# A recurrent scan on one core: another order of TensorE's groups in a chunk, and a ring of running sums twice as long

**Profile.** The page is one execution under the profiler, slowest core; times in us unless marked ns, Lnnn a source line. Parts: engine busy times, 40 slices in busy tenths (PEclk is TensorE's granted clock), DMA queues, the critical chain, the costliest instruction groups (busy, mean ns, idle before and its releaser), DMA issues. The chain is left out here.

```text
span 3234.3 us, 127310 instructions
## 1 busy us (share of the span) xinstructions
PE 2192.6 (68%) x49112; PEld 1617.7 (50%) x49112; DVE 2751.5 (85%) x10608; ACT 1331.9 (41%) x4829; POOL 1108.9 (34%) x1329
## 2 busy tenths in 40 slices
PE   0000000277777759999999999999999999656689
PEld 0000000144444447777776776777777677423379
DVE  8799999888888868888888888888888888699966
ACT  0300200045555535555455555555555555334355
POOL 0000000068888843333333333333333333244300
PEclk9999999999999965555555555555555555566789
DMA  4000000123333322222222222222222222223212
GB/s 164 0 0 0 0 0 0 53 102 133 133 133 132 129 82 46 46 46 43 46 46 46 46 45 46 43 46 46 46 46 46 45 46 46 72 96 109 68 64 102
DMA packets 379976, 197.15 MB, mean 61 GB/s; under 512 B 260016, under 2 KB 349368, under 8 KB 378296
## 3 DMA queue, kind: packets, MB, share of 16 engines
q1 hardware_dynamic: 369400, 189.38, 20.6%
q10 hardware_dynamic: 10048, 0.43, 0.2%
HBM read 98.14 MB, written 91.52 MB: 59 GB/s over the span
## 5 line engine op out<-in xcount | busy, mean ns | idle before, releaser
L1009 POOL TENSOR_TENSOR scan_lhs<-scan_raw_sb,scan_pair_mask 128x128 f32<-128x128 f32 x392 | 170.4, 455 | 1015.6 <-ACT scan_raw_sb L1048 1015.6
L1071 ACT ACTIVATE scan_sc_root<-scan_st 128x1 f32<-128x1 f32 x784 | 159.0, 203 | 624.2 <-DVE scan_st L1275 619.9
L1149 PE MATMUL scan_z_ps<-scan_grad,scan_lhs_scaled 32*32 32x32 f32 x6264 | 301.9, 246 | 117.6 <-DVE scan_grad L1292 96.2
L1001 POOL TENSOR_SCALAR scan_kq_blocks<-scan_kq_compact,constants 128x256 f32<-128x256 f32 x392 | 356.6, 926 | 9.4 <-DMA scan_kq_compact<-dram_kq_features 9.4
L728 PE MATMUL ps_qk<-constants,proj_w_nat 128*128 128x128 f32 x8 | 2.2, 434 | 510.0 <-DMA proj_b_row<-in_ttt_b_dram 510.0
L1155 PE MATMUL scan_w_ps<-scan_grad,scan_lhs_scaled 32*64 32x32 f32 x6264 | 341.8, 300 | 0.0
L424 DVE SCALAR_TENSOR_TENSOR pool<-pool,limits 128x12768 f32<-128x12768 f32 (+2 forms) x24 | 322.1, 13421 | 12.5 <-ACT pool L409 11.7
L1081 ACT ACTIVATE scan_lhs_scaled<-scan_lhs,scan_sc_rq 128x128 f32<-128x128 f32 x784 | 315.1, 402 | 16.6 <-DVE scan_sc_rq L1280 8.2
L1149 PEld LDWEIGHTS scan_z_ps<-scan_grad,scan_lhs_scaled 32*32 32x32 f32 x6264 | 190.9, 140 | 250.2 <-DVE scan_grad L1292 239.1
L1273 DVE CUSTOM_DVE_ANT_0 scan_sc_y<-scan_z_ps,scan_g_lr 128x32 f32<-128x32 f32 x784 | 149.9, 191 | 174.2 <-PE scan_z_ps L1149 155.9
L1155 PEld LDWEIGHTS scan_w_ps<-scan_grad,scan_lhs_scaled 32*64 32x64 f32 x6264 | 237.2, 199 | 50.2
(11 more groups left out here) (283 smaller groups left out, 5717.9 us busy)
## 6 DMA issues: line engine op xcount, KB each, us to landing
dram_scan_rows<-proj_row SPq DMA_DIRECT2D x98, 272.0 KB, 2.1
scan_rows<-dram_scan_rows SPq DMA_DIRECT2D x784, 34.0 KB, 2.0
dram_kq_features<-proj_kqT SPq DMA_DIRECT2D x98, 256.0 KB, 2.1
scan_kq_compact<-dram_kq_features SPq DMA_DIRECT2D x196, 128.0 KB, 2.4
image<-in_x_dram SPq DMA_DIRECT2D x8, 1568.0 KB, 19.9
dram_q_tokens<-proj_qk_rotated SPq DMA_DIRECT2D x98, 128.0 KB, 1.7
dram_scan_outputs<-scan_zbar SPq DMA_DIRECT2D x784, 16.0 KB, 1.6
fin_z<-dram_scan_outputs SPq DMA_DIRECT2D x14, 896.0 KB, 5.0
```

Source lines behind the costliest of these rows:

```text
L1001: nc.gpsimd.tensor_scalar(kqE[:, p, :, :, j // 2, j % 2, :], kqc[:, j // 2, :, p * CH:(p + 1) * CH, :], k.chan_head[:, j % 2:j % 2 + 1], N ...
L1149: last = nc.tensor.matmul(out[rows_of(r)], pairs[rows_of(r)], grads[rows_of(r)], start=False, stop=True)
```

**Starting point.**

| | before |
|---|---|
| time, median of 3 runs | 3235.26 us (3231.2 to 3238.64) |
| time of the profiled execution | 3236.11 us |
| its span | 3234.3 us |
| TensorE busy | 2192.6 us (68%) |
| VectorE busy | 2751.5 us (85%) |
| ScalarE busy | 1331.9 us (41%) |
| GpSimd busy | 1108.9 us (34%) |
| granted TensorE clock, mean | 0.712 |
| granted TensorE clock, 1400 to 1600 us | 0.50 |

**Reference program.**

```python
def step(carry, inp):
    W1c, b1c = carry
    xq, xk, xv, et = inp
    Z1 = xk @ W1c + b1c
    grad = _ln_l2_bwd(Z1, xv - xk, g, bb)
    Attn1 = jnp.tril(xq @ xk.swapaxes(-1, -2))
    b1_bar = b1c - jnp.tril(et) @ grad
    Z1_bar = xq @ W1c - et * Attn1 @ grad + b1_bar
    last_eta = et[..., -1, :, None]
    W1n = W1c - (last_eta * xk).swapaxes(-1, -2) @ grad
    b1n = b1c - (last_eta * grad).sum(-2, keepdims=True)
    return ((W1n, b1n), xq + _ln(Z1_bar, g, bb, EPS_IN))
```

**Change tried.** TensorE's order in a chunk becomes: z, causal pairs, state update, b, one matmul of the outputs' bias, queries, products, keys. The bias of half a tile is thus added in four chunks, one pair of heads in each: the first half of a tile in its chunks 4 to 7, the second half in chunks 0 to 3 of the next tile. As the running sums are read for longer, their ring has 16 places in place of 8. ScalarE's copies of outputs move from chunks 2 and 6 to chunks 3 and 7, and its key rows from chunks 3 and 4 to 4 and 5. The causal pairs now open a PSUM bank (`start`), and not the queries.

```diff
-        gsum = sb("grad_sum", [P, CH, HD])
+        gsum = sb("grad_sum", [P, 2 * CH, HD])
...
-                        if n == 2 and T > 0:
+                        if n == 3 and T > 0:
                             zbar_out(T - 1, 1 - p, 1)
-                        if n == 6:
+                        if n == 7:
                             zbar_out(T, p, 0)
-                        if n in (3, 4) and T < TILES - 1:
-                            key_rows(T + 1, 1 - p, n - 3)
+                        if n in (4, 5) and T < TILES - 1:
+                            key_rows(T + 1, 1 - p, n - 4)
...
+                def add_b_to_outputs(r, p, half):
+                    at = p * CH + half * HALF
+                    last = nc.tensor.matmul(zb_ps[half][rows_of(r), 0:HALF * HD], k.pair_ones[rows_of(r)],
+                                            gsum[rows_of(r), at:at + HALF, :].rearrange("p n d -> p (n d)"),
                                             start=False, stop=True, skip_group_check=True)
-
-                def end_half(half, part):
-                    for r in (0, 1) if part == 0 else (2, 3):
-                        last = add_b_to_outputs(r, half)
-                    if part == 1:
+                    if r == PAIRS - 1:
                         last.then_inc(zbar_done, 1)
...
+                        pe.wait_ge(grad_ready, c + 1)
+                        pe.wait_ge(lhs_ready, c + 1)
                         if not end:
-                            pe.wait_ge(grad_ready, c + 1)
-                            pe.wait_ge(lhs_ready, c + 1)
                             through_z(z_of(n + 1), lhs_s[:, n % 2, 0:PW], grad[:, n % 2, :]).then_inc(z_ready, 1)
+                        if n % HALF == 0 and T > 0:
+                            pe.wait_ge(zb_ready, 2 * T if n else 2 * T - 1)
+                        through_zbar(p, n)
+                        if not end:
                             state_update(p, n).then_inc(w_updated, 1)
-                        if n % HALF == 0 and (T > 0 or n > 0):
-                            pe.wait_ge(zb_ready, 2 * T if n else 2 * T - 1) if 2 * T > 0 else None
-                        else:
-                            pe.wait_ge(grad_ready, c + 1)
-                            pe.wait_ge(lhs_ready, c + 1)
+                        if c < TILES * CH - 2:
+                            pe.wait_ge(sum_ready, c + 1)
+                            add_b(z_of(n), p * CH + n + 1)
+                        if T > 0 or n >= HALF:
+                            add_b_to_outputs(n % HALF, p if n >= HALF else 1 - p, 1 - n // HALF)
+                        products_here = n >= HALF and T < TILES - 1
+                        if products_here and n == CH - 1 and p == 1:
+                            mean_sum()
+                        if end:
                             pe.wait_ge(w_copied, c + 1)
                         queries_base(p, n, n % 2)
-                        through_zbar(p, n)
-                        if c < TILES * CH - 2:
-                            pe.wait_ge(sum_ready, c + 1)
-                            add_b(z_of(n), (n + 1) % CH)
...
-                        if n % HALF < 2 and not (T == 0 and n < HALF):
-                            end_half(1 - n // HALF, n % HALF)
...
-                            nc.vector.scalar_tensor_tensor(out=gsum[:, (n + 1) % CH, :], in0=grad[:, n % 2, :],
-                                                           scalar=rate_s[:], in1=gmean[:] if even else gsum[:, n, :],
+                            nc.vector.scalar_tensor_tensor(out=gsum[:, (p * CH + n + 1) % (2 * CH), :], in0=grad[:, n % 2, :],
+                                                           scalar=rate_s[:], in1=gmean[:] if even else gsum[:, p * CH + n, :],
```

More of the change, by code:

```diff
@@ L1119, in add_b @@
                     for r in range(PAIRS):
[L1120 to L1125, removed]
+                        nc.tensor.matmul(out[rows_of(r)], k.pair_ones[rows_of(r)], gsum[rows_of(r), w % (2 * CH), :], start=True, stop=False)
+                def add_b_to_outputs(r, p, half):
+                    at = p * CH + half * HALF
+                    last = nc.tensor.matmul(zb_ps[half][rows_of(r), 0:HALF * HD], k.pair_ones[rows_of(r)],
+                                            gsum[rows_of(r), at:at + HALF, :].rearrange("p n d -> p (n d)"),
                                             start=False, stop=True, skip_group_check=True)
-                def end_half(half, part):
-                    for r in (0, 1) if part == 0 else (2, 3):
-                        last = add_b_to_outputs(r, half)
-                    if part == 1:
+                    if r == PAIRS - 1:
                         last.then_inc(zbar_done, 1)
@@ L1144, in queries_base @@
                         nc.tensor.matmul(zbar(n)[rows_of(r)], kqE[half, p, r // 2, n, 1].rearrange("p h t -> p (h t)"),
-                                         wsb[half, w, r // 2, :], start=(n % HALF == 0), stop=False, skip_group_check=True)
+                                         wsb[half, w, r // 2, :], start=False, stop=False, skip_group_check=True)
                 def through_z(out, pairs, grads):
@@ L1162, in through_zbar @@
                         last = nc.tensor.matmul(zbar(n)[rows_of(r)], lhs_s[rows_of(r), n % 2, PW:2 * PW], grad[rows_of(r), n % 2, :],
-                                                start=False, stop=False, skip_group_check=True)
+                                                start=(n % HALF == 0), stop=False, skip_group_check=True)
                     last.then_inc(zbar_added, 1)
@@ L1196, in tile @@
                         end = c == TILES * CH - 1
+                        pe.wait_ge(grad_ready, c + 1)
+                        pe.wait_ge(lhs_ready, c + 1)
                         if not end:
-                            pe.wait_ge(grad_ready, c + 1)
-                            pe.wait_ge(lhs_ready, c + 1)
                             through_z(z_of(n + 1), lhs_s[:, n % 2, 0:PW], grad[:, n % 2, :]).then_inc(z_ready, 1)
+                        if n % HALF == 0 and T > 0:
+                            pe.wait_ge(zb_ready, 2 * T if n else 2 * T - 1)
+                        through_zbar(p, n)
+                        if not end:
                             state_update(p, n).then_inc(w_updated, 1)
-                        if n % HALF == 0 and (T > 0 or n > 0):
-                            pe.wait_ge(zb_ready, 2 * T if n else 2 * T - 1) if 2 * T > 0 else None
-                        else:
-                            pe.wait_ge(grad_ready, c + 1)
-                            pe.wait_ge(lhs_ready, c + 1)
+                        if c < TILES * CH - 2:
[7 more added lines that the diff above has]
+                        if end:
                             pe.wait_ge(w_copied, c + 1)
                         queries_base(p, n, n % 2)
-                        through_zbar(p, n)
-                        if c < TILES * CH - 2:
-                            pe.wait_ge(sum_ready, c + 1)
-                            add_b(z_of(n), (n + 1) % CH)
-                        if n >= HALF and T < TILES - 1:
+                        if products_here:
                             first = 2 * (n - HALF)
@@ L1222, in tile @@
                             last = products(T + 1, 1 - p, first + 1)
-                            if n == CH - 1 and p == 1:
-                                pe.wait_ge(sum_ready, c + 1)
-                                last = mean_sum()
                             if n % 2 == 1:
@@ L1230, in tile @@
                             keys_base(z_of(n), *here(n + 2), (n + 1) % 2)
-                        if n % HALF < 2 and not (T == 0 and n < HALF):
-                            end_half(1 - n // HALF, n % HALF)
                 over_tiles(tile)
-                for part in range(2):
-                    end_half(1, part)
+                for r in range(PAIRS):
+                    add_b_to_outputs(r, 1, 1)
             @block.vector
```

**Predicted.** The scan was taken as bound by a loop over 784 chunks: z on TensorE, VectorE's chain to the gradient, and ScalarE's root within it. A 215 us loss less 25 us gave about +190 us: 3425 us, range 3365 to 3465.

**After the run.** The kernel now needs 4.0% more time.

The changed kernel takes 3363.5 us (median of 4 runs, 3360.79 to 3365.18), beside 3234.8 us for the kernel before in 4 runs: a ratio of 1.0399, 95% interval 1.0382 to 1.0415. It is 128.7 us slower. The prediction had the direction, but its figure was 3425 us and its range began at 3365.

The account below looks back on a forecast made before the run.

Parts of the forecast that it names:

- The copy waits for a bias of its own chunk, and the next root behind it: In chunks 3 and 7 ScalarE waits for that chunk's last bias matmul before copying outputs; the next root stands behind.
- The wait adds 1.0 to 1.3 us, taken as 1.1: Root 1.8 to 2.1 us after z, before 0.78, in chunks 3 and 7: 195 times about 1.1 is 215 us.
- 25 us come back, as the bias no longer comes in lumps of two matmuls that push z back: On TensorE, spreading the bias eases two-matmul lumps delaying the next z: 0.25 us a tile, 25 us over 98 tiles.
- The net of 190 us: Over the whole kernel: 215 us lost to the wait, 25 us given back, so about 190 us slower.
- The way to the other side, that the copy's wait is hidden: Bias ends before the next chunk's statistics, so only the smoothing is left: about 3205 us; chance of faster 0.05.

**Why the prediction was right in its direction and wrong in its size.**

The changed kernel took 3363.5 us beside 3234.8 us; the prediction had 3425 us, with a range from 3365. The main cause of the loss of 129 us is a wait of ScalarE. It works in order and copies finished outputs in chunks 3 and 7; the change let TensorE issue the last bias matmul of these outputs in the same chunk, about 0.9 us after z. ScalarE stood idle, 1.94 us in the median, until that matmul ended, and the root that VectorE needs for the next gradient stood behind the copy. The periods of chunks 3 and 7, from one root to the next, grew from 2.09 to 3.01 and from 1.96 to 2.91 us, 1.87 us a tile or 183 us over 98 tiles. The other six chunks got 0.55 us a tile, or 54 us, shorter. The difference is the 129 us measured.

Three runs bear out the cause. With ScalarE's copies and the last bias matmul a chunk apart, and the DMA queue's loads put ahead of its stores, the kernel took 3241.2 us in place of 3363.5. With the bias matmul moved to right behind z, the copies left where they were, it took 3251.4 us. ScalarE's copies moved to chunks 3 and 7 without TensorE's changes took 3231.4 us beside 3235.8 us, so their place alone costs nothing. The queue's reordering alone, on the changed kernel, brought 3.7 us. With the copies a chunk later and the queue left as it was, the kernel took 3332.5 us; there a late load held up the products (67.0 us of waits between 1400 and 2700 us, 19.7 in the changed kernel).

Step by step:

- *The copy waits for a bias of its own chunk, and the next root behind it.* Right; it holds in both chunks and sets the sign.
- *The wait adds 1.0 to 1.3 us, taken as 1.1.* Mis-sized. The root moved from 0.78 to 1.69 us after z, so 0.91 us, 195 times (two chunks in each of 98 tiles, less one) or 177 us, against the 215 us in the sum. The pieces came in at the low end or under it: the bias started 0.88 us after z (0.95 to 1.17 forecast), lasted 0.61 us (0.63), and the copy held the root back 0.16 us. Most of that is one step of the path to the bias: the sum had 0.27 us from the start of z to the next group, a distance read in the old order, where the state update follows with another size of tile. The causal pairs, with the same size of tile as z, start after 0.13. Behind them came 0.24 (0.27 at most forecast), 0.36 (0.36) and, for b, 0.15 (0.27 at most).
- *25 us come back, as the bias no longer comes in lumps of two matmuls that push z back.* Mis-sized: 54 us came back. What the step named was there and near its price: VectorE's waits for z in chunks 5 and 6, behind the lumps, fell from 0.41 and 0.36 us to 0.24 and 0.25, so 0.29 us a tile or 29 us. The sum had nothing for the rest. Of it 0.18 us a tile lie in chunk 2, where VectorE's instructions with two inputs in SBUF, stretched where they meet GpSimd's, took 1.19 us in place of 1.46. Nor was it the spreading that this needed: the new order of the groups with the bias left in its lumps gained 56 us by itself (3179.4 us beside 3235.8), and the same two waits fell to 0.26 and 0.22 us. What the spreading gives in the old order was not run.
- *The net of 190 us.* It is 129, 183 us more in chunks 3 and 7 and 54 less in the others. Both terms erred to the slow side, which put 3363.5 us 1.5 us below the range's lower end of 3365.
- *The way to the other side, that the copy's wait is hidden.* It did not come about: VectorE waited 176.0 us for the root over the whole kernel, where the kernel before had 1.7 us of idle time at that instruction.

On the neighbours the Trainium skill has a rule, in "TensorEngine Tiling (Array Packing)", section "Key Properties": changing the tiling mode, and not just the tile, drains TensorE. The traces agree in kind: 0.12 to 0.14 us between group starts where the tile size stays, 0.24 to 0.26 where it changes, behind groups of four matmuls with 32 columns. From z to the bias of a chunk with products it is 1.57 us in the new order without the spreading, in place of 1.73, with one change of size less.

**What to carry to other kernels.**

Before an operation is moved later on one engine, look at who waits for it on an engine that works in order, and what stands behind that wait: here a copy that nobody needed soon held back a square root that everybody needed. A cure has to be followed the same way: the copies moved a chunk later held back the stores, the load behind them in the queue and the products, and 31 us came where 155 to 185 had been expected. And when groups with the same size of tile can be put side by side, price each group from its neighbour, by the distances between starts in the trace.

**What the runs showed of the hardware.**

**How soon a group starts goes with the tile size of the group before it.** The order of the groups alone, with no work taken out, gave 56 us of 3236 (ratio 0.9824), about half of it as shorter waits of VectorE for z (0.33 of 0.62 us a tile). The distances between starts, 0.12 to 0.14 us where the size stays and 0.24 to 0.26 where it changes, fit this; no run changed a tile size by itself.

**Some of VectorE's instructions with two inputs in SBUF stretch beside GpSimd.** In the kernel before, GpSimd spreads the keys and queries from 2009.68 for 3.62 us, and works from 2013.91 for 0.63 us more. GpSimd's and VectorE's timelines of the kernel before:

```profile
2009.68 3.62 POOL L1001 TENSOR_SCALAR scan_kq_blocks<-scan_kq_compact,constants 128x256 f32<-128x256 f32 x4
2013.91 0.63 POOL L994 TENSOR_TENSOR scan_g_lr<-scan_g,scan_rows 128x256 f32<-128x256 f32 x1 [0.62 <-DMA scan_rows<-dram_scan_rows]
```

```profile
2013.34 0.19 DVE L1273 CUSTOM_DVE_ANT_0 scan_sc_y<-scan_z_ps,scan_g_lr 128x32 f32<-128x32 f32 x1 [0.17 <-PE scan_z_ps L1149]
2013.96 0.63 DVE L1285 SCALAR_TENSOR_TENSOR scan_sc_m<-scan_rows,scan_sc_root,scan_sc_yc 128x32 f32<-128x32 f32 x1
2014.62 0.25 DVE L1288 CUSTOM_DVE_ANT_0 scan_sc_junk<-scan_z_ps,scan_sc_m,scan_sc_rq 128x32 f32<-128x32 f32 x1
```

The instruction at 2013.96 ends with GpSimd's, at 2014.59 and 2014.54; it takes 0.63 us in place of its usual 0.25. The Trainium skill tells such a rule in "SBUF — State Buffer", section "SBUF: two separate sides": a VectorE instruction with two inputs in SBUF and a GpSimd instruction that reads SBUF take a shared pair of ports by turns, each for its whole length. The trace agrees in part. Between 1400 and 2600 us of the kernel before, 246 of the chain's instructions with two inputs in SBUF took over 0.06 us more than usual, and all 246 overlap one of GpSimd's; the instructions that read z from PSUM (L1273, L1281, L1288) never stretched (they took 192, 171 and 252 ns at most). But some 700 with two inputs in SBUF ran beside GpSimd's at their usual length, so the profile does not show the two taking turns each time; its spans of GpSimd are rough. It is a cost of when the two meet: with the copies a chunk later and the queue's loads ahead of its stores chunk 2 took 2.43 us, and 2.06 in the changed kernel. No run here moved GpSimd's work alone.
